# Attention scores as column tiles of TensorE, and a new deal of the experts' products over the steps of an LSTM

## The edit

The scores get one product per neighbour with the ones as weights (128 x 16) and `prod` as the moving side (128 columns), each in a column tile of its own and summed in PSUM over the eight key blocks. The result has heads on partitions, so ScalarE copies it (96 x 128) and a product with the identity turns it back to tokens on partitions before the softmax. The score blocks of iterations 0 on go two to each of slots 8 and 9 and one to each of slots 10 to 13. The expert units are dealt anew, one of the first layer in slots 0 to 9, and first and second layer mixed from slot 12 on. Odd units of the first layer from the ninth on are written to the queries' bank and not to that of the second layer. In iteration -1 everything from the softmax on comes one slot later.

```diff
+SCORE_BLOCKS = {8: (0, 1), 9: (2, 3), 10: (4,), 11: (5,), 12: (6,), 13: (7,)}
...
     if isinstance(i, int) and i == -1:
-        return STEPS, 0, 1, 9, 15, 15, 17
+        return STEPS, 0, 1, 10, 16, 16, 18
...
-BESIDE_LSTM = Experts([(layer, n) for layer in (W1, W2) for n in range(NET)],
-                      [2] * 10 + [0] * 6 + [2] * 4 + [1] * 12)
+BESIDE_SLOTS = ["1"] * 10 + ["", ""] + ["1", "1", "12", "12", "122", "122", "112", "12", "122", "22",
+                                        "22", "22", "2", "2", "", "2", "", "", "2", ""]
+BESIDE_LSTM = Experts(dealt("".join(BESIDE_SLOTS)), [len(slot) for slot in BESIDE_SLOTS])
...
+        def hid_ps(c, n, hb):
+
+            in_y = isinstance(c, int) and c == NCHUNK - 1 or HB * n + hb < FIRST_IN_Y
+            return (h_bank, y_bank if in_y else q_bank)[hb % 2][:, 0:CHUNK]
...
                 for j in range(3):
-                    last = pe.matmul(score_ps(c)[:, j, 2 * cb:2 * cb + 2], prod[:, cb % NPROD, j, :], head_of_s[:],
-                                     start=True, stop=True, skip_group_check=True)
-                last.then_inc(score_done, 1)
+                    pe.matmul(score_rows_ps(c)[PART_ROW * j:PART_ROW * j + HEADS, :], ones_head_s[:, cb, :],
+                              prod[:, cb % NPROD, j, :], start=(cb == 0), stop=(cb == CB - 1), skip_group_check=True,
+                              tile_position=(0, PART_ROW * j)).then_inc(score_done, 1)
+
+            def turn_scores(c):
+
+                if isinstance(c, int) and c == 0:
+                    pe.wait_ge(in_rec, 16 * 8)
+                pe.wait_ge(score_rows_ready, c + 1)
+                need(pe, shifted_ready, c)
+                pe.matmul(score_tokens_ps(c), score_rows[:], identity_s[0:3 * PART_ROW, 0:3 * PART_ROW], start=True,
+                          stop=True, skip_group_check=True).then_inc(score_turned, 1)
...
+            def keep_scores(c):
+                act.wait_ge(score_done, 3 * CB * (c + 1))
+                need(act, score_turned, c)
+                act.activation(score_rows[:], score_rows_ps(c), ACT.Identity).then_inc(score_rows_ready, 1)
```

More of the change, by code:

```diff
@@ L67 @@
 SCORE_COL = 256
-TURN_COL = SCORE_COL + 4 * HEADS
+TOKEN_COL = SCORE_COL + CHUNK
+SCORE_BLOCKS = {8: (0, 1), 9: (2, 3), 10: (4,), 11: (5,), 12: (6,), 13: (7,)}
 def attention_slots(i):
@@ L78, in attention_slots, with score_blocks, keep_scores_slot @@
     if isinstance(i, int) and i == -1:
-        return STEPS, 0, 1, 9, 15, 15, 17
+        return STEPS, 0, 1, 10, 16, 16, 18
     return 0, 4, 8, 16, 22, 22, 24
+def score_blocks(i, s, score_slot):
+    if isinstance(i, int) and i < 0:
+        return [s - score_slot] if 0 <= s - score_slot < CB else []
+    return SCORE_BLOCKS.get(s, ())
+def keep_scores_slot(i, score_slot):
+    return score_slot + CB if isinstance(i, int) and i < 0 else max(SCORE_BLOCKS) + 1
 NEXT_SLOT = 18
@@ L111, with __init__ @@
 class Experts:
-    def __init__(self, layers, counts):
-        self.all_units = [(layer, n, hb) for layer, n in layers for hb in range(HB)]
-        assert sum(counts) == len(self.all_units)
+    def __init__(self, all_units, counts):
+        self.all_units = all_units
+        assert sum(counts) == len(set(self.all_units)) == 2 * NET * HB
         self.first = [sum(counts[:s]) for s in range(len(counts) + 1)]
@@ L121, in units, with whole, dealt @@
         return self.all_units[self.first[s]:self.first[s + 1]] if s + 1 < len(self.first) else []
-BESIDE_LSTM = Experts([(layer, n) for layer in (W1, W2) for n in range(NET)],
-                      [2] * 10 + [0] * 6 + [2] * 4 + [1] * 12)
-ALONE = Experts([(W1, 0), (W1, 1), (W2, 0), (W1, 2), (W2, 1), (W1, 3), (W2, 2), (W1, 4), (W2, 3), (W2, 4)], [4] * 10)
+FIRST_IN_Y = 8
+def whole(layers):
+    return [(layer, n, hb) for layer, n in layers for hb in range(HB)]
+def dealt(text):
+    seen = {W1: 0, W2: 0}
+    units = []
+    for letter in text:
+        layer = W1 if letter == "1" else W2
+        units.append((layer, seen[layer] // HB, seen[layer] % HB))
+        seen[layer] += 1
+    return units
+BESIDE_SLOTS = ["1"] * 10 + ["", ""] + ["1", "1", "12", "12", "122", "122", "112", "12", "122", "22",
+                                        "22", "22", "2", "2", "", "2", "", "", "2", ""]
+BESIDE_LSTM = Experts(dealt("".join(BESIDE_SLOTS)), [len(slot) for slot in BESIDE_SLOTS])
+ALONE = Experts(whole([(W1, 0), (W1, 1), (W2, 0), (W1, 2), (W2, 1), (W1, 3), (W2, 2), (W1, 4), (W2, 3), (W2, 4)]), [4] * 10)
 def experts_of(i):
@@ L179, in program @@
         fw1_s, fw2_s = sb("fw1_s", [P, NET, HID]), sb("fw2_s", [P, NET, HB, P])
-        head_of_s = sb("head_of_s", [P, 2])
+        ones_head_s = sb("ones_head_s", [P, CB, HEADS])
+        score_rows = sb("score_rows", [3 * PART_ROW, CHUNK])
         spread_f, spread_s = sb("spread_f", [PARTS, CB, P]), sb("spread_s", [PARTS, CB, 3, P], F16)
@@ L242, in program @@
         proj_ps = k_bank[:, 0:CHUNK]
-        hid_ps = (h_bank[:, 0:CHUNK], y_bank[:, 0:CHUNK])
         akv_ps = [bank[:, 0:CB * B].rearrange("p (c b) -> p c b", c=CB) for bank in (h_bank, y_bank)]
@@ L259, in q_ps, with score_rows_ps, score_tokens_ps @@
             return (gates_bank[1] if early(c) and (c == 1 or cb % 2) else q_bank)[:, 0:CHUNK]
+        def score_rows_ps(c):
+            return (h_bank if early(c) else k_bank)[0:3 * PART_ROW, SCORE_COL:SCORE_COL + CHUNK]
+        def score_tokens_ps(c):
+            return (h_bank if early(c) else k_bank)[:, TOKEN_COL:TOKEN_COL + 3 * PART_ROW]
         def score_ps(c):
-            return (h_bank if early(c) else k_bank)[:, SCORE_COL:SCORE_COL + 4 * HEADS].rearrange("p (j h) -> p j h", j=4)
+            tokens = (h_bank if early(c) else k_bank)[:, TOKEN_COL:TOKEN_COL + 4 * PART_ROW]
+            return tokens.rearrange("p (j h) -> p j h", j=4)[:, :, 0:HEADS]
         def turned_ps(c):
-            return (h_bank if early(c) else k_bank)[0:PARTS, TURN_COL:TURN_COL + CHUNK]
+            return (h_bank if early(c) else k_bank)[0:PARTS, 0:CHUNK]
         def spread_ps(c, cb):
@@ L289, in program @@
         prod_ready, score_done = sem("prod_ready"), sem("score_done")
+        score_rows_ready, score_turned = sem("score_rows_ready"), sem("score_turned")
         mx_ready, shifted_ready, expd_ready, den_ready, rden_ready = (sem(n) for n in ("mx_ready", "shifted_ready", "expd_ready", "den_ready", "rden_ready"))
@@ L379, in _ @@
             sp.dma_start(wq_s[:], wq).then_inc(in_q, 16)
-            sp.dma_start(head_of_s[:], ones_head[:, 0, 0:2]).then_inc(in_q, 16)
+            sp.dma_start(ones_head_s[:], ones_head).then_inc(in_q, 16)
             sp.wait_ge(in_v, 16)
@@ L471, in scores @@
                 if cb == 0:
+                    need(pe, score_rows_ready, c)
                     if early(c):
@@ L495, in spread_weights @@
                     pe.wait_ge(q_ready, CB * c + CB)
+                    if not (isinstance(c, int) and c <= 2):
+                        pe.wait_ge(gel_ready, NET * HB * (c - 2))
                 else:
                     need(pe, term_ready, CB * c + cb - 1)
-                    if cb == 1 and not (isinstance(c, int) and c < NCHUNK and c <= 2):
-                        pe.wait_ge(gel_ready, NET * HB * (c - 2))
                     if isinstance(c, int) and c == 0 and cb == 1:
@@ L571, in hidden @@
                     pe.wait_ge(gel_ready, NET * HB * c + HB * n + hb - 1)
-                pe.matmul(hid_ps[hb % 2], fw1_s[:, n, hb * P:(hb + 1) * P], x2[:, :, :], start=True,
+                if HB * n + hb == FIRST_IN_Y + 1 and not (isinstance(c, int) and c + 3 >= NCHUNK):
+                    pe.wait_ge(q_ready, CB * (c + 3) + CB)
+                pe.matmul(hid_ps(c, n, hb), fw1_s[:, n, hb * P:(hb + 1) * P], x2[:, :, :], start=True,
                           stop=True).then_inc(hid_done, 1)
@@ L579, in expert_out @@
                     elif n == 0:
-                        pe.wait_ge(gel_ready, NET * HB * (c + 1))
+                        pe.wait_ge(gel_ready, NET * HB * c + FIRST_IN_Y)
                     else:
@@ L617, in iteration @@
                             project_kq(1, next_block(i, s))
-                        if 0 <= s - score_slot < CB:
-                            scores(i + 2, s - score_slot)
+                        for cb in score_blocks(i, s, score_slot):
+                            scores(i + 2, cb)
                         if isinstance(i, int) and i == -2 and s in prologue:
                             prologue[s]()
+                        if s == keep_scores_slot(i, score_slot) + 1:
+                            turn_scores(i + 2)
                         if isinstance(i, int) and i == 0 and s == MOD_SLOT + 1:
@@ L687, in hidden @@
                 bias = vec[:, V_B1 + HB * n + hb:V_B1 + HB * n + hb + 1]
-                act.activation(gel[:, n % NHID, hb, :], hid_ps[hb % 2], ACT.Gelu_apprx_tanh, bias=bias).then_inc(gel_ready, 1)
```

(11 more changed lines are left out.)

## The program it belongs to

```python
x = x + attention(x, cond)   # 16 heads of 64; each step looks at cond and at steps t-1, t, t+1
x = x + rnn(x, cond)         # h = tanh(x Wx + h Wh + b), over 256 steps
x = x + lstm(x, cond)        # four gates of 128, over 256 steps
x = x + moe(x, cond)         # 4 experts + 1 shared, 128 -> 512 -> gelu -> 128, top 2 by a gate
# in the attention, with j over the three neighbours:
scores = jnp.einsum('blhd,blhjd->blhj', q, K) / jnp.sqrt(jnp.float32(d))
```

## Where the time went without the edit

| what | value |
|---|---|
| time, median of 3 runs (lowest, highest) | 585.42 us (581.47, 586.25) |
| the profiled execution: time, span | 588.37 us, 586.6 us |
| TensorE busy, over the span | 524.2 us (89%) |
| VectorE, ScalarE, GpSimd busy | 322.6, 226.1, 180.9 us |
| score products in TensorE (L480), later chunks, chunks 0 and 1 | 62.9 us, 21.6 us |
| granted TensorE clock, mean of 206.9 to 268 us, of 504 to 560 us | 0.58, 0.50 |

### Profiler output for the unedited kernel

One profiled execution on the slowest core, in us unless ns is written; L12 is line 12 of the kernel. 1 busy time (PEld: TensorE's weight loads), 2 busy tenths in 40 slices (PEclk: granted clock), 3 DMA queues, 4 the chain that ended last, 5 costly groups with the idle time before them and its releaser, 6 DMA issues.

```text
span 586.6 us, 16467 instructions
## 1 busy us (share of the span) xinstructions
PE 524.2 (89%) x5707; PEld 479.1 (82%) x5707; DVE 322.6 (55%) x1749; ACT 226.1 (39%) x1311; POOL 180.9 (31%) x483
## 2 busy tenths in 40 slices
PE   5959799968999999999999999998999978987793
PEld 5958789957997999889998999898979866876572
DVE  2675136467546764575556564666466444444427
ACT  1212214222734364335533463346243733552242
POOL 0506564325341534152614251334225111100000
PEclk9998555555765575555855585558555555555558
DMA  7700000000000000000000000000000000000001
GB/s 228 219 1 1 1 2 2 1 3 2 2 3 1 2 3 2 2 3 1 0 0 0 0 0 0 0 1 2 2 2 2 1 2 3 1 2 2 1 1 36
DMA packets 8137, 7.84 MB, mean 13 GB/s; under 512 B 1960, under 2 KB 6573, under 8 KB 8077
## 3 DMA queue, kind: packets, MB, share of 16 engines
q1 hardware_dynamic: 8076, 7.07, 4.0%
HBM read 6.54 MB, written 0.52 MB: 12 GB/s over the span
## 4 chain that ended last, share of the span: by engine, by line
PE 67%; DVE 15%; ACT 8%; issue 5%; POOL 3%; DMA 1%; SPq 0%; ACTq 0%; POOLq 0%; DVEq 0%
PE gates_bank L541 10%; PE k_bank L480 10%; PE y_bank L584 8%; PE gates_bank L545 5%; PE h_bank L572 5%; PE k_bank L509 5%; PE k_bank L459 4%; PE y_bank L572 3%; PE gates_bank L525 3%; DVE cell L1039 3%; ACT cell_bank L730 3%; DVE cell_prod L1036 3%; ACT cell L717 3%; DVE h_hi L1043 2%; PE q_bank L466 2%
## 5 line engine op out<-in xcount | busy, mean ns | idle before, releaser
L541 PEld LDWEIGHTS gates_bank<-h_hi,wl_parts 128*128 128x128 f16 x2040 | 90.5, 110 | 60.3 <-DVE h_hi L1043 56.0
L799 POOL TENSOR_TENSOR r_lo<-r_full,r_hi 128x4 f16<-128x4 f32 x256 | 51.7, 202 | 242.3 <-ACT r_full L706 241.2
L541 PE MATMUL gates_bank<-h_hi,wl_parts 128*128 128x4 f16 x2040 | 96.2, 169 | 27.5 <-DVE h_hi L1043 26.6
L1036 DVE SCALAR_TENSOR_TENSOR cell_prod<-cell 128x8 f32<-128x8 f32 x256 | 44.9, 175 | 121.3 <-ACT cell L717 117.4
L717 ACT ACTIVATE cell<-gates_bank 128x16 f32<-128x16 f32 x256 | 47.2, 184 | 148.8 <-PE gates_bank L545 142.5
L584 PE MATMUL y_bank<-gel,fw_s 128*128 128x128 f32 x280 | 92.8, 456 | 0.5
L730 ACT ACTIVATE cell_bank<-cell 128x4 f32<-128x4 f32 x256 | 45.4, 177 | 87.5 <-DVE cell L1039 87.5
L1043 DVE SCALAR_TENSOR_TENSOR h_hi<-cell,cell_bank 128x4 f16<-128x4 f32 x256 | 40.4, 158 | 64.4 <-ACT cell_bank L730 64.4
L759 POOL TENSOR_TENSOR prod<-q_s,kd_s 128x384 f32<-128x384 f32 x64 | 64.3, 1006 | 28.6 <-ACT q_s L663 18.3
L584 PEld LDWEIGHTS y_bank<-gel,fw_s 128*128 128x128 f32 x280 | 70.6, 324 | 1.7 <-ACT y_all L698 1.0
L545 PE MATMUL gates_bank<-h_lo,wl_parts 128*128 128x4 f16 x1020 | 65.8, 169 | 0.0
(11 more groups left out here) (193 smaller groups left out, 964.1 us busy)
## 6 DMA issues: line engine op xcount, KB each, us to landing
fw_s<-in_fw SPq DMA_DIRECT2D x10, 256.0 KB
x_in<-in_xT SPq DMA_DIRECT2D x1, 512.0 KB, 3.6
wk_s<-in_wk SPq DMA_DIRECT2D x1, 512.0 KB, 4.3
wv_s<-in_wv SPq DMA_DIRECT2D x1, 512.0 KB, 5.7
wq_s<-in_wq SPq DMA_DIRECT2D x1, 512.0 KB, 5.8
wo_s<-in_wo SPq DMA_DIRECT2D x1, 512.0 KB, 6.0
out_y<-acc SPq DMA_DIRECT2D x1, 448.0 KB, 3.3
spread_f<-in_spread SPq DMA_DIRECT2D x6, 64.0 KB, 4.0
```

The source lines that it names most:

```text
L541: pe.matmul(gates_ps[half][:, gate, col, :], wl_parts[:, part, gate * P:(gate + 1) * P], h_hi[:], start=False, stop=False, skip_group_chec ...
L1036: dve.scalar_tensor_tensor(cell_prod[:], cell[:, 0:2, :], 1.0, cell[:, 3:5, :], ALU.add, ALU.mult).then_inc(cell_prod_ready, 1)
```

## Expected

TensorE was taken to bound iterations 1 to 5, the LSTM's chain the thin ones. Gains of 28.5 us there and about 3 us in iteration 0 took 585.4 to about 554 us, put at 556 for the clock; range 548 to 574.

## Measured

Change in run time: -2.8%.

The changed kernel takes 568.45 us (566.72 to 569.75), against 585.66 us of the kernel before on the same chip: ratio 0.9719, 95% interval 0.9665 to 0.9773. The profiled execution of the changed kernel took 566.72 us, the profiled one of before 588.37 us; both lie at the outer ends of their kernels' times, so the two traces differ by 21.7 us of span where the medians differ by 17.2 us.

The account below looks back on a forecast made before the run.

Parts of the forecast that it names:

- TensorE is the bound of iterations 1 to 5: Iterations 1 to 5, 61.8 us each, are bound by TensorE; thin ones by the LSTM's chain, 1.64 us a step.
- Three tiles side by side: Score products: the three column tiles run beside each other, so a block takes some 0.5 us instead of 1.28 us.
- The rival with only neighbouring tiles overlapping: Score products: a block takes four of six passes, 0.85 us, the kernel about 568 us; no chance of its own given.
- the scores save 6.4 us an iteration, less 0.4 us for the turn: Score slots: 0.8 us removed eight times an iteration, 6.4 us; the turning product gives back about 0.4 us.
- about 2 us for the clock: Whole kernel: full-rate clock stretches shrink in worth, so 556 us is said instead of about 554 us.
- The deal takes 0.43 us out of each of slots 0 to 9: One expert unit, 0.43 us, leaves each of slots 0 to 9 for slots with room after the scores shrank.
- Iterations 6 and 7 stay: Iterations 6 and 7 stand at the floor of 1.64 us a step and do not change.
- Iteration 0 gains 3 us: Iteration 0 has no experts, and its score slots fall to the floor: about 3 us won.
- The first two iterations gain nothing: First two iterations: GpSimd's products pace the scores, copy and turn lengthen the softmax's path; counted as zero.

## Looking back

### Why the prediction was right about the direction and 12 us too low

The forecast was 556 us in a range of 548 to 574, faster by over 1% with a chance of 0.89; measured were 568.45 us, a ratio of 0.9719 (0.9665 to 0.9773). The main cause of the gain is the new score products. With them alone, beside the old deal of the expert units, the kernel took 562.95 us against 584.52 us of the kernel before (ratio 0.965, 0.9603 to 0.9696), more than the whole gain; the new deal beside them costs 5.0 us (567.96 us in the same group of runs), and beside the old scores it cost 12 us (596.61 us).

Inside the scores the gain has two parts: 23.4 us came with the new form of the products (128 streamed columns, not yet side by side), with which the full rate lasted longer, and 7.5 us with letting them run side by side. Moving the blocks alone had cost 9.6 us. The parts are told apart by putting them on one at a time beside the old deal (the first three rows are of one group of runs, the last four of another, in which the kernel before took 584.5 us):

| kernel | us | mean granted clock, 200 to 440 us |
|---|---|---|
| before | 584.2 | 0.59 |
| score blocks moved to slots 8 to 13, old products | 593.8 | 0.60 |
| then products that stream 128 columns, over 96 rows, not side by side | 570.4 | 0.68 |
| then in three column tiles, side by side | 563.0 | 0.64 |
| then the new deal: the changed kernel | 568.0 | 0.56 |
| the changed kernel, its scores not side by side | 567.4 | 0.66 |
| before, with the new deal alone | 596.6 | 0.55 |

The clock is that of one trace of each kernel; the first trace of the changed kernel had 0.57. The new form in the old slots was not run, so the sizes of the parts hold for this order.

Step by step:

- **TensorE is the bound of iterations 1 to 5, the LSTM's chain of 1.64 us a step elsewhere: right for iterations as a whole.** Single slots of iterations 1 to 5 stood near the chain's time already, as told below. The floor was measured again at 1.64 us, and an iteration went from 61.7 to 58.5 us.
- **Three tiles side by side make a block 0.5 us instead of 1.28 us at the lower rate: right.** It took 0.55 us, or 0.49 us as one of two in a row, and 0.27 us so at the full rate. The 0.5 us was an estimate; the kernel before has no column tiles. Two blocks of 128 columns took 2.64 us one after the other and 0.98 us side by side, both in slot 8 of iteration 0 at the lower rate, which is 2.7 times. The rival with only neighbouring tiles overlapping, 0.85 us a block, named 568 us, the measured time, but its mechanism did not happen; that the number fits is luck.
- **So the scores save 6.4 us an iteration, less 0.4 us for the turn: the price was right, the worth was not.** With the new scores alone iterations 1 to 5 took 290.2 us instead of 308.3 us, 3.6 us an iteration and not 6.0. One reason is the floor: slots 12 to 14 fell from 2.19 to 1.65 us, where the LSTM's chain of 1.64 us stopped them, so of 0.73 us saved in products 0.54 us showed. The other is the clock, which the sum took as it was. Without the tiles the changed kernel took 567.4 us, the same as with them, though a block then cost 1.3 us at the lower and 0.7 us at the full rate: TensorE had the full rate for 20 us of iteration 3 in place of 7 us (14 us in the second trace of the changed kernel), the mean clock from 200 to 440 us was 0.66 in place of 0.57 and 0.56, and what tiles save in products was lost in clock. Only beside the old deal did the tiles show, by 7.5 us. I counted about 2 us for the clock; the mean clock of the middle of the run went from 0.64 to 0.56 with the deal and from 0.68 to 0.64 with the tiles.
- **The deal takes 0.43 us out of each of slots 0 to 9, from 2.3 to 1.9 us in slots 0 to 7, and fills room elsewhere: wrong, and the step that failed most.** The starting point was misread. In the kernel before only slots 0 to 3 stood at 2.3 us or more (2.29 to 2.63 us); slots 4 to 7 stood at 1.56 to 1.72 us in the median of iterations 1 to 5, because the full rate came in slots 2 to 4. First products of LSTM steps 1, 2, 5 and 6 of iteration 3 (slot 1 took 2.32 us, slot 5 took 1.71 us):

```profile
270.59 0.40 PE L541 MATMUL gates_bank<-h_hi,wl_parts 128*128 128x4 f16 x8
272.91 0.40 PE L541 MATMUL gates_bank<-h_hi,wl_parts 128*128 128x4 f16 x8
...
279.04 0.35 PE L541 MATMUL gates_bank<-h_hi,wl_parts 128*128 128x4 f16 x8
280.75 0.34 PE L541 MATMUL gates_bank<-h_hi,wl_parts 128*128 128x4 f16 x8
```

Slots 0 to 7 together took 15.3 us with the new scores beside the old deal, and 15.1 and 15.6 us in the two traces with the new deal. Slots 0 to 2 got shorter, but with one unit instead of two the full rate came in slots 4 to 7 and not in slots 2 to 4, and in iterations 1, 2 and 5 of the second trace it did not come in them at all. With scores not side by side, where the mean clock stayed at 0.68 and 0.66, the same deal made no loss (570.4 to 567.4 us, in two groups of runs whose intervals overlap). And slots 16 to 18 and 20 had no room: with three units each they take 1.87 to 1.91 us in the median, where they took 1.64 to 1.79 us beside the old deal. In iteration 6 of the first trace of the changed kernel, at the lower rate, they took 1.90, 1.87, 1.87 and 1.90 us. There the first unit takes 0.57 us, not 0.43 us. The rows of the kernel before had that price too (0.56 us for the first unit of a slot, 225.36 to 225.92 us), and I used the other one for all.
- **Iterations 6 and 7 stay: wrong by 1.3 us**, 103.4 to 104.7 us together, mostly by those same slots of iteration 6.
- **Iteration 0 gains 3 us: right.** Its steps 1 to 31 went from 57.1 to 54.2 us.
- **The first two iterations gain nothing: wrong the other way.** The first LSTM product came at 81.2 us instead of 85.2 us. In iteration -1 score blocks of 1.28 us and the recurrence's products had stood in line on TensorE, and a block began every 1.59 us (mean of six, from 57.50 us). With blocks of 0.3 to 0.55 us one began every 1.25 us, and TensorE waited 0.3 to 0.8 us for GpSimd's products before most of them.

In the first trace of the changed kernel this adds up: 4.0 us before the LSTM, 2.9 us in iteration 0, 15.7 us in iterations 1 to 5 (28.5 us were forecast), less 1.3 us in iterations 6 and 7, is 21.3 of 21.7 us. In the second trace iterations 1 to 5 gained 13.2 us. So the shortfall of iterations 1 to 5 was about 13 to 15 us, and the 4 us before the LSTM, which the forecast put at nothing, hid a part of it.

Why the same product costs in two forms led to 593.8 and 570.4 us in the same slots is read from the clock: the full rate (1.00) ended in slot 8 or 9, during the old products of 2 columns behind 128 x 128 weights, and went on through the new ones to slot 14 or 15, so that slots 10 to 13 took 1.5 to 1.7 us and not 2.2 us. That form and clock go together is shown by these runs; which property of the new form the clock follows (more columns streamed, or narrower weights) was not tried apart. The copy and the turn were in both new forms, so their own cost beyond TensorE's 5.7 us was not measured alone.

### What to carry to other kernels

A cheaper product is not a faster kernel by its difference when TensorE's clock moves: read the granted clock stage by stage before and after, and price each slot at both levels. Here, thinning out a dense run of float32 products from two units a slot to one went with a fall of the mean granted clock from 0.64 to 0.56, so a part that evens out the load should be tried alone; it was 5 us of loss inside a gain of 17 us. Read the length of every slot before taking something out of it, for slots 4 to 7 were already near the floor. Price the first float32 product of 128 columns in a slot (0.57 us here, at a clock of 0.50) separately from those that follow (0.43 us).

### What the runs showed of the hardware that was not expected

- Six float32 matmul instructions with 2 moving columns and 128 x 128 weights take 1.28 us at the lower and 0.69 us at the full rate, and six with 128 moving columns take 1.32 us (half of 2.64 us for two blocks) and 0.71 us. The two forms cost nearly the same, yet they went with different clocks: 0.60 against 0.68 from 200 to 440 us, in the same slots.
- At the lower rate the first float32 product of 128 columns took 0.57 us where float16 products stood before it, and 0.56 us where float32 products of 2 columns did; the products of the same kind that followed took 0.43 us each.
- TensorE's busy share in these traces does not tell the two levels apart. In the changed kernel it was busy for 47.47 of 48 us at 0.50, and for 6.38 of 7 us at 0.99. So TensorE busy for 99% of 48 us stayed at the lower one. In each of the eight traces 232 of the 240 stretches of 1 us from 200 to 440 us stood at 0.50 or at 1.00, and the other eight between them.
- The same kernel gets its full rate in different slots of different iterations: the changed kernel's slot 8 took 1.60 us in iteration 3 and 2.27 us in iteration 5. Two traces of it differ too: slot 4 of iteration 3 took 1.89 us in one and 1.57 us in the other.
